# Patch embedding, attention and eight experts: earlier scores for expert 1, sums of expert 2 opened without zero products

## The edit

- Expert 1's scores for chunks 0 and 1 are transposed (`Y1`), copied, stored and loaded back as soon as chunk 1 has them; POOL scales those two chunks in its list (`X0`, `X1`), and chunk 2 follows alone. The splits of chunk 0 and 1's first pieces are moved from units 10 and 11 to 8 and 9, those of chunk 2's (0,4) and (0,5) from unit 12 to 14.
- Expert 1's sums are read in units 25 to 33 rather than 22 to 28. Expert 2 leaves the loop, which now covers experts 3 to 6; its first products start their banks themselves, each chunk when its old sums were read, and the five products with zeros are gone.
- The gate products of chunk 0 are in two parts (`m0`, `M0`), the special columns of expert 0 are a stage of their own (`D03`), and the orders are new: one token tile (`F210`) before `T00`, `F21` before `A1` on DVE, `q20`, `A2`, `X0c` and others moved, the tanh of `v23` apart from it (`w23`).
- The last stores are in pieces of 3, 2, 2 and 2 tiles, and the last sums wait for their own products (`last_mm`).

The diff, cut; waits and semaphore numbers that only follow from it are left out.

```diff
+OUT_PIECES = ((0, 3), (3, 5), (5, 7), (7, 9))
...
-        PE_ORDER = """F20 T00 T01 F210 Q00 F211 Q01 F212 S00 Q02 S01 T10 Q03 S02 T11 S03 q10 k10 A0 v10 V00 q11 k11 V01 v11
-                   S10 q12 k12 O00 V02 v12 S11 T20 q13 k13 O01 V03 v13 S12 T21 O02 S13 O03 A1 q20 k20 V10 v20 q21 k21 v21
-                   S20 q22 k22 V11 v22 S21 q23 G00 k23 G01 S22 V12 M0 v23 S23 O10 O11 V13 X00 X01 A2 O12 V20 H00 O13 V21
-                   H01 H02 V22 H03 O20 D00 V23 D01 G10 O21 G11 O22 M1 O23 D02 X10 X11 H10 H11 H12 G20 H13 G21 M2 D10 D11
-                   X20 X21 D12""".split()
+        PE_ORDER = """F20 F210 T00 T01 F211 Q00 F212 Q01 S00 Q02 S01 T10 Q03 S02 T11 S03 q10 k10 A0 v10 V00 q11 k11 V01 v11
+                   S10 q12 k12 O00 V02 v12 S11 T20 q13 k13 O01 V03 v13 S12 T21 O02 S13 q20 O03 A1 k20 V10 v20 q21 k21 v21
+                   S20 q22 k22 V11 v22 S21 q23 G00 k23 G01 S22 V12 m0 O10 S23 M0 v23 A2 O11 V13 O12 X00 V20 X01 H00 O13 V21
+                   H01 H02 V22 H03 O20 D00 V23 D01 G10 O21 G11 O22 M1 D02 O23 X10 X11 Y1 H10 H11 G20 H12 G21 M2 H13
+                   X20 X21 D03 D10 D11 D12""".split()
         ACT_ORDER = """F2 W1 U0 U1 U2 B0 T00 T01 q00 v00 U3 q01 v01 E0 B1 q02 v02 T10 q03 v03 T11 L0 q10 A0 v10 B2 q11 P00
-                    v11 q12 P01 v12 T20 q13 P02 v13 T21 P03 L1 A1 q20 v20 q21 v21 q22 N0 P10 G00 q23 G01 P11 v22 K0
-                    v23 X0 L2 P12 X00 X01 A2 H00 P13 H01 P20 H02 I00 H03 P21 I01 N1 G10 P22 G11 P23 K1 X1 X10 X11
-                    H10 I10 H11 N2 H12 I11 G20 H13 G21 K2 X2 X20 X21""".split()
-        DVE_ORDER = """F10 A0 F11 B0 F20 C0 A1 W1 F21 W0 T00 T01 U1 U2 Q00 B1 C1 Q01 A2 E0 B2 Q02 C2 T10 Q03 T11 L0 U3 Q10
-                    R00 Q11 P00 R01 Q12 P01 R02 T20 Q13 P02 R03 T21 P03 L1 O0 N0 Q20 Z0 Q21 R10 Q22 R11 P10 Q23 P11 G0
-                    R12 L2 P12 R13 P13 H00 R20 O1 N1 H01 P20 R21 H02 Z1 H03 R22 P21 P22 R23 P23 G1 J00 O2 N2 Z2 H10 J01
-                    J02 H11 J03 J04 H12 J05 J10 H13 J11 J12 G2 J13 X20 J14 X21 J15""".split()
-        POOL_ORDER = "A0 C0 A1 T0 C1 A2 T1 C2 T2 O0 Z0 O1 Z1 O2 Z2".split()
+                    v11 q12 P01 v12 T20 q13 P02 v13 T21 P03 L1 q20 A1 v20 q21 v21 q22 N0 P10 G00 q23 G01 P11 v22 I00 L2 P12
+                    K0 A2 v23 X0 X00 P13 X01 w23 H00 H01 P20 H02 I01 H03 P21 N1 G10 P22 G11 P23 K1 X1 X10 X11 Y1
+                    H10 N2 H11 I10 G20 H12 G21 I11 K2 X2 H13 X20 X21""".split()
+        DVE_ORDER = """F10 A0 F11 B0 F20 C0 F21 A1 W1 W0 T00 T01 U1 U2 Q00 B1 C1 Q01 A2 E0 B2 Q02 C2 T10 Q03 T11 L0 U3 Q10
+                    R00 Q11 P00 R01 Q12 P01 R02 T20 Q13 P02 R03 T21 P03 L1 O0 N0 Q20 Z0 Q21 R10 Q22 R11 P10 Q23 P11
+                    R12 L2 G0 P12 R13 J00 P13 R20 H00 O1 N1 H01 P20 R21 H02 Z1 H03 R22 P21 P22 R23 P23 G1 O2 N2 Z2 H10 J01
+                    J02 H11 J03 J04 H12 J05 J10 J11 G2 J12 J13 H13 X20 X21 J14 J15""".split()
+        POOL_ORDER = "A0 C0 A1 T0 C1 A2 T1 C2 O0 Z0 O1 T2 Z1 O2 Z2 X0 X1".split()
...
+        EARLY = TPC * (NCH - 1)
...
-            for j in range(2, NCH * RAW + 1):
+            for j in range(2, NCH * (RAW + 1) + 1):
                 unit(j // NCH, j // NCH % 2, j % NCH)
             with loop(0, LOOPED // 2) as pair:
                 for i in range(2):
-                    e, par = pair * 2 + (RAW + i), (RAW + i) % 2
+                    e, par = pair * 2 + (RAW + 1 + i), (RAW + 1 + i) % 2
...
-                pieces = {10: [(1, 0), (1, 1)], 11: [(1, 2), (1, 3)]}.get(i, [])
-                return [(0, 4), (0, 5)] if (e, i) == (1, 0) else pieces
+                first = {8: [(1, 0), (1, 1)], 9: [(1, 2), (1, 3)]}
+                second = {2: [(0, 4), (0, 5)], 10: [(1, 0), (1, 1)], 11: [(1, 2), (1, 3)]}
+                return (second if e else first).get(i, [])
...
-            return bank[4 if (c, k) == (NCH - 1, 1) else 7]
+            return bank[{(1, 1): 6, (2, 1): 4}.get((c, k), 7)]
...
-            sp.wait_ge(raw_ready, 2)
-            sp.dma_start(raw_rows.rearrange("e (s n) -> s e n", n=P), rows[0:TILES * NEXP, 0, :]
-                         ).then_inc(rows_out, 16)
+            raw_tiles = raw_rows.rearrange("e (s n) -> s e n", n=P)
+            sp.wait_ge(early_ready, 2)
+            sp.dma_start(raw_tiles[0:EARLY], rows[0:EARLY * NEXP, 0, :]).then_inc(rows_out, 16)
             sp.dma_start(raw_rows_sp, rows_sp[:]).then_inc(rows_out, 16)
             sp.wait_ge(rows_out, 32)
-            sp.dma_start(sB[:, 1, NSP:], raw_rows[1:2, :].to_broadcast([P, T])).then_inc(sB_in[1], 16)
-            sp.dma_start(sB[:, 1, 0:NSP], raw_rows_sp[1:2, :].to_broadcast([P, NSP])).then_inc(sB_in[1], 16)
+            sp.wait_ge(o_lo, MK * NCH)
+            sp.dma_start(sB[:, 1, NSP:NSP + EARLY * P], raw_rows[1:2, 0:EARLY * P].to_broadcast([P, EARLY * P])
+                         ).then_inc(early_in, 16)
+            sp.dma_start(sB[:, 1, 0:NSP], raw_rows_sp[1:2, :].to_broadcast([P, NSP])).then_inc(early_in, 16)
+            sp.wait_ge(raw_ready, 1)
+            sp.dma_start(raw_tiles[EARLY:], rows[0:(TILES - EARLY) * NEXP, 0, :]).then_inc(rows_out, 16)
+            sp.wait_ge(rows_out, 48)
+            sp.dma_start(sB[:, 1, NSP + EARLY * P:], raw_rows[1:2, EARLY * P:].to_broadcast([P, T - EARLY * P])
+                         ).then_inc(sB_in[1], 16)
...
-            for i in range(TILES // 3):
-                sp.wait_ge(out_ready, 3 * (i + 1))
-                sp.dma_start(out_patch[:, 3 * i:3 * i + 3], OUT[:, 3 * i:3 * i + 3]).then_inc(out_done, 16)
+            sp.wait_ge(out_ready, OUT_PIECES[0][1])
+            sp.dma_start(out_patch[:, 0:OUT_PIECES[0][1]], OUT[:, 0:OUT_PIECES[0][1]]).then_inc(out_done, 16)
             sp.wait_ge(osp_ready, 1)
             sp.dma_start(out_spec, osp).then_inc(out_done, 16)
-            sp.wait_ge(out_done, 16 * (1 + TILES // 3))
+            for a, b in OUT_PIECES[1:]:
+                sp.wait_ge(out_ready, b)
+                sp.dma_start(out_patch[:, a:b], OUT[:, a:b]).then_inc(out_done, 16)
+            sp.wait_ge(out_done, 16 * (1 + len(OUT_PIECES)))
...
+            def scaled_chunk(par, c):
+                a, w = col0(c), width(c)
+                for k in range(EK):
+                    ins = G.tensor_tensor(X32[:, k, a:a + w], y2T[:, k, a:a + w], sB[:, par, a:a + w], ALU.mult)
+                ins.then_inc(xs_ready, 1)
...
+                elif stage[0] == "X":
+                    pool.wait_ge(y2T_ready, EK * (c + 1))
+                    pool.wait_ge(o_lo, MK * NCH)
+                    pool.wait_ge(early_in, 32)
+                    scaled_chunk(1, c)
...
-            next_tokens(1, 1)
+            pool.wait_ge(y2T_ready, EK * NCH)
+            pool.wait_ge(sB_in[1], 16)
+            scaled_chunk(1, NCH - 1)
...
+                elif stage == "Y1":
+                    act.wait_ge(early_mm, 1)
+                    A.activation(rows[0:EARLY * NEXP, 0, :], bank[7][0:EARLY * NEXP, 0:P], ACT.Copy
+                                 ).then_inc(early_ready, 1)
+                    A.activation(rows_sp[:], bank[7][0:NEXP, P:P + NSP], ACT.Copy).then_inc(early_ready, 1)
...
+                if e is None and i in (5, 7):
+                    dve.wait_ge(last_mm, {5: 1, 7: TPC}[i])
+                    steps.wait()
+                elif i in (0, 3, 5):
...
-                               (1, {22: (0, 2), 23: (2, 3), 24: (3, 5), 28: (5, 9)})):
+                               (1, {25: (0, 2), 26: (2, 3), 29: (3, 4), 30: (4, 5), 31: (5, 6), 32: (6, 7), 33: (7, 9)})):
...
+                    first = static and e == 1
+                    if i == (8 if first else 6):
+                        dve.wait_ge(ew_hi, e + 4)
+                        if first:
+                            dve.wait_ge(ew_lo, 12)
+                    for piece in ({8: (0,), 9: (1,), 10: (2, 3), 11: (4, 5)}.get(i, ()) if first else
+                                  (i - 6,) if 6 <= i else ()):
+                        weights_lo(1 - par, piece)
...
-                if isinstance(e, int) and (e, c) == (RAW, 0):
-                    sums_beside((RAW * NCH + 1) * HK)
...
-            def zero_sums(banks):
-                for b_ in banks:
-                    mm(bank[b_][:, :], zero16[:], k16[:, 0:BANK], start=True, stop=False,
-                       skip_group_check=True)
...
-                                       start=static and e < RAW and TPC * c + i in FIRST_IN_BANK, stop=False,
+                                       start=static and e <= RAW and TPC * c + i in FIRST_IN_BANK, stop=False,
                                        free=True)
+                    if static and (e, c) == (NEXP - 1, NCH - 1):
+                        ins.then_inc(last_mm, 1)
...
+            def down_specials(e, par):
+
+                static, jb = isinstance(e, int), par % 2
+                for k in range(EK):
+                    o = k * NEXP * NSP
+                    spec = bank[0][:, 0:2 * EK * NEXP * NSP].rearrange("p (h x) -> p h x", h=2)
```

(92 more changed lines are left out.)

30 lines of the change are left out of this document (10 added, 20 removed).

## The program it belongs to

```python
h = tok(x)                       # 32 images, 36 patches of 768: patches @ W + b, + position, layer norm
h = concat(cls_tok, h)           # 38 tokens of 256 per image
h = h + attn(layernorm(h))       # q, k, v of 512; softmax over 8 heads; a decaying state
                                 # scanned along the tokens; sigmoid gate; @ Wo; layer norm
y = layernorm(h).reshape(-1, 256)
scores = softmax(y @ wg)                                # 8 experts
top_scores, sel = top_k(scores.T, 1024)                 # each expert takes its best 1024 tokens
routed = y[sel] * top_scores
out = (silu(routed @ w1) * (routed @ w3)) @ w2          # hidden width 512, per expert
h = h + zeros.at[sel].add(out)
```

## The kernel as it stood

| | before |
|---|---|
| median of 3 runs | 450.16 us (448.73 to 456.99) |
| the profiled execution, time | 450.18 us |
| its span | 448.4 us |
| PE busy | 412.4 us (92%) |
| DVE busy | 308.7 us (69%) |
| ACT busy | 189.1 us (42%) |
| POOL busy | 98.5 us (22%) |

### One profiled run, no edit

How to read it: one execution, slowest core, us unless ns; L and a number is a source line. 1 busy time by engine, 2 the same in 40 slices (tenths; PEclk the granted TensorE clock), 3 DMA queues, 4 the chain that set the end, 5 groups by cost and what they waited for, 6 DMA issues and landing times.

```text
span 448.4 us, 8051 instructions
## 1 busy us (share of the span) xinstructions
PE 412.4 (92%) x2972; PEld 286.0 (64%) x2972; DVE 308.7 (69%) x656; ACT 189.1 (42%) x368; POOL 98.5 (22%) x100
## 2 busy tenths in 40 slices
PE   6869998998878997899889999999999999999995
PEld 5747666575466663556556666767767776776664
DVE  4997799976966679976986665664674583663363
ACT  5457664664355644332424334333433433443321
POOL 1253210300202005040661232152062060100000
PEclk9989999979989997999999999999999999999999
DMA  8900060000000023003450050040032000000002
GB/s 274 407 15 1 20 263 1 1 1 0 0 1 1 1 72 127 1 1 83 169 193 1 2 194 1 1 189 6 0 113 80 0 0 0 1 0 2 0 37 77
DMA packets 7742, 26.24 MB, mean 59 GB/s; under 512 B 2030, under 2 KB 2510, under 8 KB 6558
## 3 DMA queue, kind: packets, MB, share of 16 engines
q1 hardware_dynamic: 7678, 25.82, 15.6%
q0 software_dynamic: 32, 0.00, 0.0%
HBM read 24.50 MB, written 1.32 MB: 58 GB/s over the span
## 4 chain that ended last, share of the span: by engine, by line
PE 67%; DVE 22%; issue 4%; ACT 4%; DMA 1%; SPq 1%; POOL 0%; DVEq 0%; ACTq 0%
PE bank L1257 19%; PE bank L1258 19%; PE bank L1259 19%; PE bank L1417 3%; PE bank L1352 2%; DVE front_weights L1055 2%; DVE front L1047 2%; DVE front L849 2%; DVE front L1185 2%; DVE front L1187 1%; DMA front<-xT 1%; DVE stats L857 1%; PE bank L1508 1%; DVE front L1192 1%; DVE front L1196 1%
## 5 line engine op out<-in xcount | busy, mean ns | idle before, releaser
L1047 DVE SCALAR_TENSOR_TENSOR front<-bank,front 128x384 f32<-128x384 f32 (+1 forms) x88 | 48.7, 554 | 75.9 <-PE bank L1259 74.0
L710 ACT ACTIVATE front_weights<-front 128x384 f16<-128x384 f32 (+1 forms) x88 | 46.1, 523 | 98.4 <-DVE front L1047 98.4
L1257 PE MATMUL bank<-front,wh 128*128 128x384 f16 (+1 forms) x240 | 79.1, 330 | 4.9 <-issue 2.0
L700 ACT ACTIVATE front<-bank 128x384 f32<-128x384 f32 (+1 forms) x96 | 46.1, 480 | 82.5 <-PE bank L1259 71.3
L1258 PE MATMUL bank<-front,wh 128*128 128x384 f16 (+1 forms) x240 | 79.2, 330 | 0.0
L1259 PE MATMUL bank<-front,wl 128*128 128x384 f16 (+1 forms) x240 | 78.9, 329 | 0.0
L632 POOL TENSOR_TENSOR odd_chunk<-y2T,front 128x384 f32<-128x384 f32 (+1 forms) x42 | 50.7, 1238 | 106.0 <-DMA front<-raw_rows_sp 38.5
L1257 PE MATMUL bank<-wh,front_weights 128*128 128x256 f16 x264 | 72.0, 273 | 1.8 <-DVE front L950 1.2
L1055 DVE TENSOR_TENSOR front_weights<-front,front_weights 128x384 f16<-128x384 f32 (+1 forms) x88 | 60.5, 687 | 18.8 <-ACT front_weights L710 18.1
L1259 PE MATMUL bank<-wh,front_weights 128*128 128x256 f16 x264 | 72.0, 273 | 0.0
L1258 PE MATMUL bank<-wl,front_weights 128*128 128x256 f16 x264 | 72.0, 273 | 0.0
(11 more groups left out here) (217 smaller groups left out, 722.3 us busy)
## 6 DMA issues: line engine op xcount, KB each, us to landing
wst<-w SPq DMA_DIRECT2D x8, 1024.0 KB, 5.2
wst<-w SPq DMA_DIRECT2D x8, 512.0 KB, 6.4
front<-score_rows SPq DMA_DIRECT2D x6, 576.0 KB, 6.3
front<-xT SPq DMA_DIRECT2D x4, 576.0 KB, 8.3
wst<-wqkv SPq DMA_DIRECT2D x1, 1536.0 KB, 13.8
front<-xT SPq DMA_DIRECT2D x3, 384.0 KB, 4.9
out_patch<-front SPq DMA_DIRECT2D x3, 384.0 KB, 2.4
wst<-tok_w SPq DMA_DIRECT2D x3, 256.0 KB, 3.8
```

Of the source, the lines that this page charges most:

```text
L700: A.activation(sg[:, m % 2, 0:w], hidden_bank(static, e, i, 0)[:, 0:w], ACT.Silu, scale=1.0 if is_lean(e, c) else 1.0 / (SXS * SW)).then_i ...
L710: A.activation(Hh[:, (par + c) % 2, m, 0:w], Tt[:, m % 2, 0:w], ACT.Copy).then_inc(h_hi, 1)
L1047: V.scalar_tensor_tensor(out=Tf[:, c, m, 0:w] if is_lean(e, c) else Tt[:, m % 2, 0:w], in0=hidden_bank(static, e, i, 1)[:, 0:w], scalar=ST ...
L1257: mm(out, ah, bh, start=start and i == 0, stop=False, skip_group_check=free)
```

## Forecast, written ahead of the run

PE was taken to set the end, with no gap from about 270 us; the gain lay earlier, where PE waits for DVE. The terms, less 0.4 us for transposes, summed to 10.2 us saved: 440.0 us predicted, range 435.0 to 445.5 us.

## Timing with the edit

Faster: a run takes 0.97% less time than it did.

| | before | after |
|---|---|---|
| median | 449.69 us (448.73 to 456.99, 4 runs) | 444.99 us (444.35 to 445.65, 4 runs) |
| the profiled execution: time, span | 450.18, 448.4 us | 444.76, 442.9 us |
| PE, DVE busy | 412.4, 308.7 us | 414.7, 306.1 us |

After to before is 0.9903, with a 95% interval of 0.9875 to 0.993. One of the four executions of the kernel before, 456.99 us, was in a slow state and is left out of this ratio. The kernel is 4.7 us faster, about half of the 10.2 us that the prediction added up.

The account below looks back on a forecast made before the run.

Parts of the forecast that it names:

- the new start: At the kernel's start, a token tile ahead of T00 fills about 1 us of a 2.8 us wait of PE.
- the gain of over 2%: Whole kernel: faster by over 2%, chance 0.57, against 0.40 for within 2% and 0.03 for slower by over 2%.
- The early scores: At 170 to 175 us, scaling chunks 0 and 1 earlier saves 2.2 us of PE's gap and 1.3 us of low clock.
- the moved sums: At 210 to 225 us, expert 1's sums leave full DVE; PE's gap and the rank copy wait give 1.7 us.
- the opened banks: Expert 2's sums opened by their own products: no wait for sums (1.27 us), no five zero products (1.25 us); 2.5 us.
- the end: At the kernel's end, two of the four last sums run before the last product: 0.6 us.
- the new stage orders: Token tile ahead of T00, about 1 us; split gate products and new orders between 84 and 155 us, 1.3 us.
- new transposes: Added transposes cost 0.4 us, counted against the gains.
- The other new orders: Between 84 and 155 us, where PE idles some 9 us, split gate products and new orders may give 1.3 us.
- The way to the other side: Early scores arrive late, POOL still works beside the search, DVE stays full, waits only move: some 452 us.

## Afterwards

### Why the forecast was too large: the late part came, the new start cost more than it gave

**What was measured, and its main cause.** The change brings 4.7 us (449.69 to 444.99 us). That is inside the range given, 435.0 to 445.5 us, but less than half of the 10.2 us added up, and not the gain of over 2% that was held likeliest. The early scores, the moved sums, the opened banks and the end save about 8 us; the new stage orders, which were to bring 2.3 us more, cost 2.0 us. (The last 1.3 us between these figures and 4.7 us lies in the kernel before, whose median was 449.69 us beside the change and 451.04 us where the 8 us were measured.) Of the orders put back alone the dearest is the start of the lists: with that as before, the kernel took 440.79 us, 4.2 us less than the change. With the new start kept and its two waits filled with products of zeros, the kernel took 441.22 us, 3.8 us less: what the start costs comes back almost whole with TensorE's clock.

**The early scores: right in kind, too large.** (A unit is a quarter of the hidden width for one chunk of one expert; unit 8 is the first beside the search, unit 95 the last of all.) The prediction gave them 3.5 us, 2.2 us of PE's gap at 170 to 175 us and 1.3 us of the low clock behind it. Units 8 to 20 took 46.1 us before and 43.4 us after, 2.7 us less. With the scaling of all chunks put back behind the last load the gap came back (six DVE instructions in 4.96 us, PE busy for 1.58 us), and these units took 46.3 us again. The time was 448.34 us, 3.3 us more than the change, but spread with the clock: 444.89 us at 0.988, 450.29 us at 0.970. What was too large is the share that the remaining third leaves: POOL scales chunk 2 from 169.9 to 172.7 us, still beside the search. The timeline of DVE after the change (start, us, what) has the same pair of splits without POOL and with it:

```profile
167.14 1.02 DVE L884 SCALAR_TENSOR_TENSOR front<-odd_chunk,front 128x386 f16<-128x386 f32 x2
...
170.57 0.83 DVE L1076 TENSOR_TENSOR lo<-lo,inc 128x8 int32<-128x8 int32 x1
171.33 1.81 DVE L884 SCALAR_TENSOR_TENSOR front<-odd_chunk,front 128x384 f16<-128x384 f32 x2
```

1.02 us alone, 1.81 us beside POOL; the tiny instruction ahead of it takes 0.83 us where it takes 0.16 us elsewhere. The Trainium skill, page "SBUF — State Buffer", section "SBUF: two separate sides", says that VectorE operations with two SBUF inputs and GpSimd operations that read SBUF exclude each other on a shared port pair, the later one waiting for the whole of the other. This trace agrees: the third of POOL's work that is left cost DVE about 1.5 us (0.79 us on the pair, 0.67 us on the tiny instruction).

**Expert 1's sums, expert 2's banks, the end: right in their sum.** For the sums moved out of 210 to 225 us 1.7 us were forecast, for the banks opened by their own products 2.5 us, for the end 0.6 us. Units 20 to 28 took 30.0 us before and 26.4 us after, 3.6 us of the 4.2 us; PE's idle 1.8 us and the 1.25 us of zero products at 234 to 237 us are gone. The end took 10.3 us from unit 95 and takes 9.1 us, 1.2 us less. Together with the early scores and 0.4 us for new transposes this part was put at 7.9 us. With all four stage lists as before and the rest of the change kept, the kernel took 443.01 us beside 451.04 us, 8.0 us less. That the sum is met so closely is in part luck: the early scores brought 0.8 us less than forecast, the end 0.6 us more.

**The step that failed: the start.** The prediction let a token tile ahead of the first transposes (T00) fill 1 us of a 2.8 us wait and booked that as gain. It counted the wait, and not when the tile's operands come nor what ends the wait. The tile needs the low half that DVE splits (L884), and PE got there first; the timeline of PE after the change shows it (in brackets the idle time before and what ended it):

```profile
26.54 0.28 PE L1295 MATMUL bank<-front_weights,front 128*128 128x256 f16 x1 [1.58 <-DVE front L884]
...
28.94 0.26 PE L1527 MATMUL bank<-k,Y 2*128 2x2 f32 x1 [1.14 <-ACT Y L787]
```

and before, the one wait that was to be filled:

```profile
27.25 0.22 PE L1481 MATMUL bank<-k,Y 2*128 2x2 f32 x1 [2.84 <-ACT Y L755]
```

The one wait became two, of 1.58 and 1.14 us, and T00 starts 1.7 us later (in a second profile of the change 1.1 us later). The tile on PE did not delay it, since PE waited once more behind the tile: T00's own rows came late. ACT makes them from what POOL has prepared, and the split, moved up on DVE for the tile, ran beside POOL. After the change, DVE, POOL and ACT:

```profile
25.12 1.36 DVE L884 SCALAR_TENSOR_TENSOR front<-front 128x1152 f16<-128x1152 f32 x1
25.17 1.40 POOL L612 TENSOR_SCALAR var_eps<-mean 128x4 f32<-128x4 f32 x1 [5.44 <-DVE mean L895]
28.29 2.07 ACT L787 ACTIVATE Y<-H,shift,rstd 128x256 f32<-128x256 f32 x4 [3.67 <-POOL shift L617]
```

and before, POOL and ACT, with the split at 26.76 us:

```profile
24.63 0.23 POOL L598 TENSOR_SCALAR var_eps<-mean 128x4 f32<-128x4 f32 x1 [5.44 <-DVE mean L860]
26.60 2.07 ACT L755 ACTIVATE Y<-H,shift,rstd 128x256 f32<-128x256 f32 x4 [0.92 <-POOL shift L603]
```

POOL's small instruction took 1.40 us in all six profiles with the new start and 0.23 or 0.24 us in the five with the old: again DVE and POOL run beside each other, and here POOL is the one that waits (its instruction ends at 26.57 us, the split at 26.48 us). The order of DVE made T00 late by 1.2 us. The rest of the 1.7 us stands ahead of it and differs between executions of the same kernel.

The dearer part came behind that: a longer stretch at the lower of the clock's two levels, 1.2 instead of 2.4 GHz. From 24 to 36 us the granted clock was 0.72 in both profiles of the change, 0.86 before and 0.86 with the old start put back. Over a whole execution the change had a mean clock of 0.973 to 0.985, with the old start 0.988 to 0.992, with the filled waits 0.992 to 0.996. The step from 0.977 to 0.992 of a 440 us span is 13 us less at half speed (0.015 x 440 us x 2), up to 6.6 us of PE's work, and 3.8 us of time came of it, with T00 as late as in the change. The second profile of the change and the one with the filled waits differ in their stretches at the lower level by the first alone, 6.8 us long; unit 0 came at 109.6 us in the one and at 107.7 us in the other. The Trainium skill, page "TensorE: Matmul & The Clock Gate", section "Part 1: The HAM clock gate (the "warmup" mystery)", puts it thus: "the default state is throttled, and activity releases the throttle." The filled waits agree with it, since products that compute nothing brought the clock of that stretch from 0.72 to 1.00. The prediction priced the clock only where it read it before, at 175 us, and took its return for granted (it did return there); that an order of stages could lower it elsewhere was in no term.

**The other new orders: not the 1.3 us forecast.** Between 84 us and unit 8 PE idled 8.2 us before, and 7.6 and 8.1 us in the two profiles of the change: the waits moved to other stages. (Of the some 9 us that the prediction read between 84 and 155 us the trace before has 7.9 us.) The end of the front lists costs as well. With the last products of expert 0 (D03, D10, D11 and H13) put back to their old places the kernel took 441.87 us, 3.1 us less than the change; in the change D03, D10 and D11 stand behind the last transposes and H13 behind the last gate products, PE has no gap from 150 us to unit 8, and the clock is 0.81 from 151 to 160 us. In all six profiles with the new end the clock is at its lower level for 3.4 us between 151 and 162 us, in the five with the old end nowhere from 137 to 172 us; in the change H13's eight products run there, 4.52 us where the eight of H12 just before took 2.75 us. What the orders between do is bounded only from a sum: all lists old took 443.01 us, only the start old 440.79 us, so that the new lists behind the start bring 2.2 us together although their end costs. The parts do not simply add up, and a kernel with both start and end put back was not tried.

**The way to the other side did not come.** The prediction's strongest way to a slower kernel was that the early scores arrive too late. They were loaded in time: POOL scaled the first two chunks from 144.7 to 149.2 us, 18 us before DVE split the first of them.

**What stays open.** What brings the clock down at a given place is not shown. The low stretches later in the front (103 to 110 us, 137 to 141 us) stand in one profile of the change and not in the other, so that they come and go between executions of one kernel. Nor does the start settle the clock from 24 to 36 us by itself: with all lists old, one profile has 0.72 there with the old start as well, and with the end alone put back the fastest execution has 0.86 with the new one. The mean clocks of the timed runs tell the starts apart more clearly: 0.988 or more in the four with the new lists and the old start, 0.985 or less in the eight of the change. Filled waits helped the new lists only: with the old lists they made the changed kernel slower (445.50 against 443.01 us) and the kernel before as well (452.14 against 450.68 us), although its clock from 24 to 36 us rose from 0.86 to 1.00. A higher clock is thus not by itself a shorter time. Whether the tile on PE and the split on DVE would each have cost as much alone was not tried: they were put back together.

### What to carry to other kernels

Before a stage is pulled forward into a wait of an engine that takes its stages in a fixed order, look up when its operands are ready, and what the work that readies them will run beside: here the filler waited itself, and the split moved up for it held up the very chain that ended the wait. Price the granted clock of TensorE stage by stage, before and after, as a term of its own: two kernels with the same products and another start differed by 4.2 us, and 42 products of zeros brought 3.8 us of it back. Such products in a wait are a cheap test of whether a loss is the order or the clock, but not a cure: in two of the kernels here they cost more than they brought. When a contention is reduced to a third, look where the third lands before two thirds of its cost are booked as gain.

### What the runs showed of the hardware that was not expected

- An edit of a few stages at 25 us changed the mean clock of the whole execution: 0.973 to 0.985 with the new start, 0.988 to 0.992 with the old one, 0.992 to 0.996 with the new start and 42 products of zeros.
- The times of one kernel follow its granted clock: with the end of the front lists put back, one execution at 0.996 took 436.44 us and three at 0.979 to 0.981 took 441.6 to 442.6 us; with the early scores taken back, 444.89 us at 0.988 and 450.29 us at 0.970.
- A POOL instruction on 128x4 values took 1.40 us beside a split on DVE that had begun 0.05 us before it, and 0.23 us without.
- Filled waits are not free: 128 products of zeros made the kernel before 1.5 us slower, at a higher clock (0.982 to 0.989).
